# The 42-column remainder of both halves of an FFN weight in one stationary

## The edit

In the last step (j = 21) the 42 columns of the half a and the 42 of the half g are packed into one stationary: a in columns 0 to 41, g in columns 64 to 105, zeros in columns 42 to 63, and 106 and 107. Eight matmuls then write both halves into one PSUM bank, partitions 0 to 41 and 64 to 105. Gelu reads partitions 64 to 105, waits for the whole step, and writes partitions 0 to 41 as before; the bias of g moves to the same partitions. The last block of w1 grows from 84 to 108 elements per row and k-tile, and with it the float32 and bf16 buffers, and the size of the quarter that each copy of w1 moves.

```diff
--- before.py
+++ after.py
@@ -28,7 +28,10 @@
 NJ = 22
 JLN = [128] * 21 + [42]
 JOFF = [j * 2 * 1024 * 128 for j in range(NJ)]
-W1PN = 2 * 1024 * HID
+
+LW = 108
+JW = [2048] * 21 + [8 * LW]
+W1PN = JOFF[21] + 128 * JW[21]
 W2MN = 128 * 21 * 128 + 42 * 128
 W2PN = 8 * W2MN
 WQN = 1024 * 512
@@ -442,13 +445,12 @@
             s.wait_ge(k.mm_w2, f4 * 8 + r4 - NJ + 1)
     dst = k.wring(n)
     if r < NJ:
-        ln = JLN[r]
         if f % NC == 0:
-            for q in range(JOFF[r] // W1Q, (JOFF[r] + 2048 * ln - 1) // W1Q + 1):
+            for q in range(JOFF[r] // W1Q, (JOFF[r] + 128 * JW[r] - 1) // W1Q + 1):
                 s.wait_ge(k.pc_w1[l][q], 16)
         for h in range(2):
-            src = bass.AP(k.b_w1.tensor, l * W1PN + JOFF[r] + h * 1024 * ln, [[16 * ln, 64], [1, 16 * ln]])
-            s.dma_start(out=dst[h * 64:h * 64 + 64, 0:16 * ln], in_=src).then_inc(k.ld_w[n % 4], 16)
+            src = bass.AP(k.b_w1.tensor, l * W1PN + JOFF[r] + h * 64 * JW[r], [[JW[r], 64], [1, JW[r]]])
+            s.dma_start(out=dst[h * 64:h * 64 + 64, 0:JW[r]], in_=src).then_inc(k.ld_w[n % 4], 16)
     else:
         m = r - NJ
         if f % NC == 0:
@@ -704,6 +706,11 @@
     elif f < 7:
         t.wait_ge(k.v_od, (f + 2) * 4)
     w = k.wring(n)
+    if j == NJ - 1:
+        for kt in range(8):
+            ins = t.matmul(k.psF[0:LW, b, :], w[:, kt * LW:(kt + 1) * LW], k.stgF[:, f % 2, kt, :], start=kt == 0, stop=kt == 7)
+        ins.then_inc(k.mm_a, 1)
+        return
     for kt in range(8):
         if j == 0:
             t.wait_ge(k.a_app, f * 8 + kt + 1)
@@ -963,11 +970,17 @@
 def act_gelu(k, a, f, j):
     l = f // NC
     ln = JLN[j]
-    a.wait_ge(k.mm_g, f * NJ + j + 1)
+    if j < NJ - 1:
+        a.wait_ge(k.mm_g, f * (NJ - 1) + j + 1)
+    else:
+        a.wait_ge(k.mm_a, f * NJ + NJ)
     if f * NJ + j >= 2:
         a.wait_ge(k.v_gate, f * NJ + j - 1)
     col = CB1G + l * NJ + j
-    a.activation(k.gel[0:ln, j % 2, :], k.psF[0:ln, 2 * (j % 2) + 1, :], AF.Gelu, bias=k.cols[0:ln, col:col + 1]).then_inc(k.a_gel, 1)
+    if j < NJ - 1:
+        a.activation(k.gel[:, j % 2, :], k.psF[:, 2 * (j % 2) + 1, :], AF.Gelu, bias=k.cols[:, col:col + 1]).then_inc(k.a_gel, 1)
+    else:
+        a.activation(k.gel[0:ln, j % 2, :], k.psF[64:64 + ln, 2 * (j % 2), :], AF.Gelu, bias=k.cols[64:64 + ln, col:col + 1]).then_inc(k.a_gel, 1)
 
 
 
@@ -1570,7 +1583,8 @@
         for h, o in ((0, CB1A), (1, CB1G)):
             b = b1[l][h * HID:(h + 1) * HID]
             cols[:, o + l * NJ:o + l * NJ + 21] = col(b[:21 * 128])
-            cols[0:42, o + l * NJ + 21] = b[21 * 128:]
+            q = 0 if o == CB1A else 64
+            cols[q:q + 42, o + l * NJ + 21] = b[21 * 128:]
     qs, ks = arr('ffn_q_scale'), arr('ffn_k_scale')
     rot = np.roll(np.arange(64), 32)
     shared = {'params': cols}
@@ -1589,6 +1603,12 @@
         for j in range(NJ):
             ln = JLN[j]
             ag = np.stack([w1[l][:, h * HID + j * 128:h * HID + j * 128 + ln] for h in range(2)])
+            if j == NJ - 1:
+                last = np.zeros((8, 128, LW), np.float32)
+                last[:, :, 0:42] = ag[0].reshape(8, 128, 42)
+                last[:, :, 64:106] = ag[1].reshape(8, 128, 42)
+                blocks.append(last.transpose(1, 0, 2).ravel())
+                continue
             blocks.append(ag.reshape(2, 8, 128, ln).transpose(2, 0, 1, 3).ravel())
     shared['w1p'] = np.ascontiguousarray(np.concatenate(blocks))
     blocks = []
```

## The computation

```python
def _layer(x, wqkv, qs, ksc, wo, lg, lb, w1, b1, w2, b2):
    ...                                   # windowed attention, x = x + o @ wo
    h = shift_token(x)
    h = (h - mu) / jnp.sqrt(var + 1e-05) * lg + lb
    h = h @ w1 + b1                       # w1: 1024 x 5460, the halves a and g
    a, g = jnp.split(h, 2, axis=-1)
    h = a * jax.nn.gelu(g, approximate=False)
    x = x + h @ w2 + b2
    return x
...
xn = _layernorm(x)
x = x + _L0_attn_ref(xn, ...) + _L0_ffn_ref(xn, ...)   # a scan over time with a projection, and the two layers
```

## Where the time went without the edit

| | |
|---|---|
| time before, median of 3 runs | 1630.39 us (lowest 1629.32) |
| the profiled execution's own time | 1631.88 us |
| its span (slowest core) | 1630.3 us; cores from 1615.9 to 1630.3 |
| TensorE busy (matmul) | 1446.8 us, 89% of the span |
| VectorE, ScalarE, GpSimd busy | 716.2, 623.4, 261.6 us |
| chain that ended last, by engine | TensorE 76%, DMA 11%, VectorE 5%, ScalarE 3%, issue 3% |
| chain, lines of the first product | line 710 17%, line 713 17% |
| waits of TensorE at line 710 for a weight load | 18.2 us, 5 times |

### One profiled run, no edit

How to read it: one execution, slowest core, us unless ns; L and a number is a source line. 1 busy time by engine, 2 the same in 40 slices (tenths; PEclk the granted TensorE clock), 3 DMA queues, 4 the chain that set the end, 5 groups by cost and what they waited for, 6 DMA issues and landing times.

```text
span 1630.3 us, 22125 instructions; the slowest of 8 cores (1615.9 to 1630.3 us)
## 1 busy us (share of the span) xinstructions
PE 1446.8 (89%) x7040; PEld 646.6 (40%) x7040; DVE 716.2 (44%) x1350; ACT 623.4 (38%) x878; POOL 261.6 (16%) x211
## 2 busy tenths in 40 slices
PE   1555586778999999999999999999999999987988
PEld 1232232233444444444444444444444444543444
DVE  2352777333634463446344634463346434432212
ACT  3454443433353535452435254525452453210110
POOL 2232444301110121002101210020003002020120
PEclk8687898989999999999999999999999999999999
DMA  9899724596598458965897589655245436677673
GB/s 178 172 196 135 155 48 98 78 180 149 136 189 165 123 148 188 166 159 144 186 177 163 155 181 167 159 148 159 82 134 143 117 91 181 184 221 209 163 231 117
DMA packets 107728, 251.59 MB, mean 154 GB/s; under 512 B 33508, under 2 KB 43108, under 8 KB 103648
## 3 DMA queue, kind: packets, MB, share of 16 engines
q1 hardware_dynamic: 64720, 206.07, 45.4%
q0 software_dynamic: 42896, 44.12, 21.0%
HBM read 281.51 MB, written 56.61 MB: 207 GB/s over the span
## 4 chain that ended last, share of the span: by engine, by line
PE 76%; DMA 11%; DVE 5%; ACT 3%; issue 3%; SPq 1%; DVEq 0%; POOL 0%; ACTq 0%; POOLq 0%
PE psF L730 20%; PE psF L710 17%; PE psF L713 17%; PE psX L610 8%; DMA big<-w_b 6%; PE psX L671 3%; PE psF L610 3%; PE psX L640 2%; DVE big L1110 2%; DMA wq<-wqo_b 2%; PE psX L659 2%; PE psF L659 1%; DMA ssm<-big 1%; ACT tmp L944 1%; PE psX L743 1%
## 5 line engine op out<-in xcount | busy, mean ns | idle before, releaser
L710 PE MATMUL psF<-stgF,big 128*128 128x512 bf16 (+1 forms) x1408 | 337.6, 383 | 20.9 <-DMA big<-w_b 18.2
L730 PE MATMUL psF<-big 128*128 128x512 bf16 (+1 forms) x1408 | 340.6, 382 | 6.2 <-DMA big<-w_b 6.2
L713 PE MATMUL psF<-stgF,big 128*128 128x512 bf16 (+1 forms) x1408 | 333.5, 380 | 0.0
L1251 DVE SCALAR_TENSOR_TENSOR big<-psF,cols,gel 128x512 bf16<-128x512 f32 (+1 forms) x176 | 132.0, 750 | 378.5 <-PE psF L713 283.1
L970 ACT ACTIVATE gel<-psF,cols 128x512 bf16<-128x512 f32 (+1 forms) x176 | 120.1, 683 | 278.1 <-PE psF L710 277.4
L944 ACT ACTIVATE tmp<-psX,ebias 128x1024 bf16<-128x1024 f32 (+3 forms) x152 | 159.1, 1046 | 141.0 <-PE psX L640 140.6
L710 PEld LDWEIGHTS psF<-stgF,big 128*128 128x128 bf16 (+1 forms) x1408 | 135.7, 99 | 177.9 <-issue 33.1
L713 PEld LDWEIGHTS psF<-stgF,big 128*128 128x128 bf16 (+1 forms) x1408 | 138.4, 98 | 167.5 <-issue 2.7
L730 PEld LDWEIGHTS psF<-big 128*128 128x128 bf16 (+1 forms) x1408 | 125.8, 98 | 184.2 <-issue 65.0
L1220 DVE TENSOR_TENSOR tmp<-tmp,mask 128x256 bf16<-128x256 bf16 (+1 forms) x152 | 54.6, 360 | 241.9 <-ACT tmp L944 241.3
L1430 POOL TENSOR_SCALAR ri<-ss 128x8 f32<-128x8 f32 x64 | 16.4, 256 | 794.6 <-DVE ss L1179 753.1
(11 more groups left out here) (121 smaller groups left out, 1353.1 us busy)
## 6 DMA issues: line engine op xcount, KB each, us to landing
big<-w_b SPq DMA_DIRECT2D x336, 256.0 KB
big<-w_b SPq DMA_DIRECT2D x64, 672.0 KB
wq<-wqo_b SPq DMA_DIRECT2D x30, 1024.0 KB, 8.5
w_b<-w1p POOLq DMA_DIRECT2D x8, 2730.0 KB, 74.2
w_b<-w2p POOLq DMA_DIRECT2D x4, 2730.0 KB, 80.2
big<-x SPq DMA_DIRECT2D x16, 512.0 KB, 11.9
wqo_b<-wqo POOLq DMA_DIRECT2D x8, 1024.0 KB, 29.1
wq<-x SPq DMA_DIRECT2D x4, 2048.0 KB, 14.4
```

Of the source, the lines that this page charges most:

```text
L710: ins = t.matmul(k.psF[0:ln, b + 1, :], w[:, (8 + kt) * ln:(9 + kt) * ln], k.stgF[:, f % 2, kt, :], start=kt == 0, stop=kt == 7)
L713: ins = t.matmul(k.psF[0:ln, b, :], w[:, kt * ln:(kt + 1) * ln], k.stgF[:, f % 2, kt, :], start=kt == 0, stop=kt == 7)
L730: ins = t.matmul(k.psF[:, m % 2, :], k.wring(n)[0:ln, j * 128:(j + 1) * 128], k.hid(j)[0:ln, :], start=j == 0, stop=j == NJ - 1)
L1251: v.scalar_tensor_tensor(k.hid(j)[0:ln, :], k.psF[0:ln, 2 * (j % 2), :], k.cols[0:ln, col:col + 1], k.gel[0:ln, j % 2, :], ALU.add, ALU.mu ...
```

## A guess before measuring

TensorE was taken to bound the kernel where the change acts. From 1630.4 us, 13.9 for 64 matmuls came off and about 1 was given back for the first unit's weight loads: 1617.5 us, range 1612 to 1630.

## On the chip

The kernel now needs 1.4% more time.

The changed kernel takes 1652.53 us (median; lowest 1651.36) against 1630.62 us for the kernel before: slower, ratio 1.0136, 95% interval 1.0119 to 1.0153. In some executions the cores of a die run at a lower granted clock and take longer; medians are of all executions, ratios and intervals of the others alone. In the profiled executions (1631.88 and 1656.77 us) the span of the slowest core grew from 1630.3 to 1655.2 us, while TensorE's busy time hardly moved (1443.9 us after 1446.8). The 64 matmuls are gone all the same: behind the first unit's last multiply (from 460 and from 494 us on) TensorE is busy for 1129.7 us, where it was 1140.4; up to there it is busy for 314.2 us, where it was 306.5.

The account below looks back on a forecast made before the run.

Parts of the forecast that it names:

- likeliest case: Whole kernel: time changes by less than 2% either way, chance 0.91; forecast 1617.5 us against 1630.4.
- what the copies' new shape would cost: Copies of w1, outer dimension 35 to 3: no cost counted, being issued 95 us or more ahead of use.
- the strongest rival: First unit: w1 copies two to four times as long, stall 30 to 50 us, about 1660; slower by over 2% 0.07.
- The term for the matmuls: Last step of each of eight units: eight matmuls fewer, about 1.74 us each unit, 13.9 us in all.
- What the change adds: Last step: gelu (0.68 us) and multiply (0.74 us) behind one another, hidden because their tile is read several us later.

## Review

### Why the prediction was wrong

The prediction was 1617.5 us, from 1612 to 1630, faster by 0.8%; measured was 1652.53 us, slower by 1.4%. Its likeliest case, a change of less than 2%, came about by luck: a loss of GpSimd's time that it did not count happened to stay under 2%.

**The main cause.** The new last block of w1 makes a quarter 1371 rows of 1024 instead of 1365, and the copy function, which looks for a divisor near the square root, now finds 3 x 457 where it found 35 x 39. With three outer rows GpSimd is held 37.8 us at the issue of the third copy, the normalizers of q and k wait behind it in GpSimd's program, and TensorE stands still for 35.3 us, where its longest wait of that kind was 3.2 us. Two runs bear this out from both sides: the old kernel with only the 3-outer shape lost 32.7 us (lowest 1662.96 against 1630.27 us), and the changed kernel with only that copy issued later took 1620.02 us, though its copies were as slow as the changed kernel's (93.6 us to land, where those took 90.7). The changed kernel with w1 padded, so that the copies have 35 outer rows again, had no hold and was also faster than the kernel before (lowest 1621.85 us; ratio 0.9915, interval 0.9841 to 0.9989).

**The step that failed: what the copies' new shape would cost.** The prediction named the fall of the outer dimension from 35 to 3 as the strongest rival and gave it about 1660 us, but as a delay of the weights of the first unit, with copies two to four times as long; that 1660 is near the outcome is luck. As the copies are issued 95 us or more ahead of their use, it dismissed that. The copies did take longer, by a factor of 1.6 (median 90.7 us after 57.7 to land, among the four of the first layer), and the weights were in time: TensorE waited 15.7 us for those of the first product, 18.2 before. What failed is that it put the issue of a copy at nothing for GpSimd, without asking what stands behind that issue; the runs showed 37.8 us there. A copy whose data is needed late can still hold the engine that issues it, and GpSimd also computes the normalizers that attention needs at once. The prediction read the copies from the side of their readers alone.

**The term for the matmuls was sound.** It took 1.74 us for the eight matmuls that a unit's last step loses; the one step read closely (the fourth unit's) shows 1.73. That 64 fewer of them give time is shown by the time from the end of the first unit's first product to that of the eighth, 10.1 us shorter than before in the changed kernel with the copies' 35 outer rows put back.

**What the change adds does not quite hide.** Gelu of the last step now waits for the whole step. The prediction looked for the reader of gelu's and the multiply's output, which comes several us later, and found no cost. The cost is in ScalarE's order: gelu of the last step now falls between the first scores of attention and their exponential, which starts 2.22 us after the scores in place of 1.88, and TensorE's wait for it is 1.47 us in place of 1.13. That is most of why a unit gave 1.5 us, not 1.74; eight units at that give 12 us where 13.9 were counted.

**Without the hold** the forecast would nearly have held: with the third copy issued later 1620.02 us was measured, inside the range of 1612 to 1630.

### What to carry to other kernels

When a buffer's size changes, follow it into every function that derives a shape from it: a factor search can fall from 35 to 3 for six rows more, and the fault shows up in a stage that the diff doesn't seem to touch. For a DMA issued from an engine that also computes, ask not only when its data is needed but what stands behind its issue on that engine. And work that is moved behind a step is to be checked against the order of its own engine, not only against the reader of its result.

### What the runs showed of the hardware

- A copy's outer dimension set how much of the 16 DMA engines it used: with 3 outer rows a copy of w1 almost alone had a share of 0.21 and 40 GB/s, with 35 outer rows 0.49 and 102 GB/s. In the changed kernel with 35 outer rows put back it was 0.50 and 101, in the old kernel with 3 outer rows 0.21 and 40. When several copies and other loads were in flight, this mattered less: the first copy landed in 98.4 us after 75.9.
- With three outer rows GpSimd could not issue a third copy until the first had landed: in the changed kernel the first copy landed at 99.1 + 98.4 = 197.5 us and the third issue is at 197.85; in the old kernel with 3 outer rows at 198.9 and 199.24; with the third copy moved later at 206.6 and 206.97, after 1.54 us of holding. Over all eight cores of these three runs, 21 were held, and on each the third issue comes 0.3 to 0.4 us after the first copy landed; the other three cores, of the run with the later copy, reached the issue when it had landed, and were not held. With 35 outer rows the third was issued at 162.16 us with the first still in flight until 97.5 + 75.9 = 173.4 us, and without a hold. Which limit holds the issue, no run here shows. An estimate from the Trainium skill, "DMA: Bandwidth & Descriptors", section "Why a DMA increments its semaphore by 16 and not by 1", gives 457 rows of such a copy to each of its engines, and 195 with 35 outer rows. A limit on one engine does not follow from that: from 162 to 198 us the first two copies together ran at a share of 0.43 and 78 GB/s, twice those of one copy, so they hardly shared engines.
- An issue itself took 2.5 us in place of 1.6, and the packets of GpSimd's (software) DMA queue rose from 42896 to 76432, for about as many bytes (44.12 and 44.35 MB). Nearly all of the added ones are small: the core's packets under 512 B rose from 33508 to 66996. Why the same rows make more packets is not shown.
